# All four key low parts on GpSimd at a batch change, and ptl of bank 0 ahead of the rotary products

**Trace summary.** The page is one execution under the profiler, slowest core; times in us unless marked ns, Lnnn a source line. Parts: engine busy times, 40 slices in busy tenths (PEclk is TensorE's granted clock), DMA queues, the critical chain, the costliest instruction groups (busy, mean ns, idle before and its releaser), DMA issues.

```text
span 2348.0 us, 54471 instructions
## 1 busy us (share of the span) xinstructions
PE 2267.3 (97%) x16695; PEld 2101.3 (89%) x16695; DVE 1790.6 (76%) x4824; ACT 1018.3 (43%) x2265; POOL 983.2 (42%) x1112
## 2 busy tenths in 40 slices
PE   6799999999999999999999999999999999999975
PEld 5799998999999998999989999899999999899974
DVE  7866678777787778777787777877778777866665
ACT  2344444444544445444454444444354344544430
POOL 4323244434534435434454444443453443433325
PEclk9999999999999999999999999999999999999997
DMA  6211124223233223323323323322323322322225
GB/s 218 77 59 66 65 93 127 87 90 116 94 94 118 97 78 124 100 83 115 112 75 119 114 84 96 120 91 92 116 86 102 118 90 85 113 95 86 89 94 165
DMA packets 138769, 237.35 MB, mean 101 GB/s; under 512 B 16144, under 2 KB 91536, under 8 KB 138624
## 3 DMA queue, kind: packets, MB, share of 16 engines
q1 hardware_dynamic: 114000, 153.34, 22.0%
q0 software_dynamic: 16560, 67.51, 7.3%
q10 hardware_dynamic: 8064, 14.68, 1.6%
HBM read 148.01 MB, written 87.47 MB: 100 GB/s over the span
## 4 chain that ended last, share of the span: by engine, by line
PE 87%; DVE 8%; issue 2%; ACT 2%; DMA 1%; POOL 0%; DVEq 0%; POOLq 0%; ACTq 0%; SPq 0%
PE S L1435 38%; PE O L1526 29%; PE W L1512 9%; PE S L1596 3%; PE M L1443 2%; PE M L1435 2%; DVE kl L989 1%; PE S L1577 1%; DVE bank_max L1000 1%; DVE ptl L1011 1%; DVE turned_x L968 1%; PE M L1550 1%; DVE vl L995 0%; DVE turned_x L1124 0%; PE M L1549 0%
## 5 line engine op out<-in xcount | busy, mean ns | idle before, releaser
L1526 PE MATMUL O<-vh,pth 128*128 128x256 f32 x2048 | 586.4, 286 | 9.2 <-DVE ptl L1011 9.2
L1526 PE MATMUL O<-vh,ptl 128*128 128x256 f32 x2048 | 575.5, 281 | 0.0
L1526 PE MATMUL O<-vl,pth 128*128 128x256 f32 x2048 | 574.4, 280 | 0.0
L744 ACT ACTIVATE pth<-W 128x512 fp32r<-128x512 f32 x512 | 293.0, 602 | 539.8 <-PE W L1512 535.8
L1011 DVE TENSOR_TENSOR ptl<-W,pth 128x512 fp32r<-128x512 f32 x512 | 335.1, 684 | 141.0 <-ACT pth L744 140.7
L1435 PE MATMUL S<-kh,qh 128*128 128x512 f32 x1024 | 427.5, 417 | 7.3 <-DVE kl L989 4.4
L1000 DVE TENSOR_REDUCE bank_max<-S 128x1 f32<-128x512 f32 x512 | 337.7, 684 | 110.7 <-PE S L1435 109.3
L1435 PE MATMUL S<-kh,ql 128*128 128x512 f32 x1024 | 406.1, 397 | 0.0
L1435 PE MATMUL S<-kl,qh 128*128 128x512 f32 x1024 | 405.2, 396 | 0.0
L736 ACT ACTIVATE prob<-S,neg_max 128x512 f32<-128x512 f32 x512 | 344.7, 686 | 137.9 <-DVE neg_max L1006 137.9
L1526 PEld LDWEIGHTS O<-vh,pth 128*128 128x128 f32 x2048 | 386.7, 189 | 18.9 <-DVE ptl L1011 12.9
(11 more groups left out here) (290 smaller groups left out, 4625.5 us busy)
## 6 DMA issues: line engine op xcount, KB each, us to landing
taken_rows<-expert_rows SPq DMA_DIRECT2D x116, 386.0 KB, 3.3
q_in<-q_rotated SPq DMA_DIRECT2D x64, 256.0 KB
x<-in_x SPq DMA_DIRECT2D x64, 256.0 KB, 3.1
xa<-in_x SPq DMA_DIRECT2D x61, 256.0 KB, 3.0
y<-in_expert_b SPq DMA_DIRECT2D x116, 128.0 KB, 3.4
q_rotated<-q_rot ACTq DMA_DIRECT2D x56, 256.0 KB, 2.4
cs<-cos_table SPq DMA_DIRECT2D x61, 128.0 KB, 2.5
cs<-sin_table SPq DMA_DIRECT2D x61, 128.0 KB, 2.8
```

The source lines that it names most:

```text
L744: act.activation(pth[:, k % 2, :], W[k % 2][:, :], ACT.Copy).then_inc(p_high, 1)
L1526: last = pe.matmul(O[:, 0:DIM], l_[:, k % 2, js], r_[:, t, :], start=(k == 0 and j == 0 and l_ is pth and r_ is vh), stop=(k == KB - 1 and ...
```

**Old kernel.**

- time, median of 3 runs: 2349.35 us (2348.22 to 2350.14)
- profiled execution: its time / span of its trace: 2350.89 us / 2348.0 us
- TensorE matmul (PE) busy: 2267.3 us, 97%
- VectorE (DVE) busy: 1790.6 us, 76%
- ScalarE (ACT) busy: 1018.3 us, 43%
- GpSimd (POOL) busy: 983.2 us, 42%
- chain that ended last, by engine: PE 87%, DVE 8%, issue 2%, ACT 2%
- rotary product, VectorE, line 968: 684 ns each, 240 of them
- ptl, VectorE, line 1011: 684 ns each, 512 of them

**Task.**

```python
h = _layernorm(x) * (1 + ca) + sa
xq, xk, xv = h @ wq.T, h @ wk.T, h @ wv.T
xq, xk = apply_rotary(xq, cos, sin), apply_rotary(xk, cos, sin)
attn = softmax(xq @ xk.T / sqrt(256))
x = x + ga * ((attn @ xv) @ wo.T)
h = _layernorm(x) * (1 + cb) + sb
# expert of each token: argmax of relu(h @ w1 + b1) @ w2 + b2
x = x + gb * (h @ expert_W[e] + expert_b[e])
```

**Change tried.** GpSimd makes kl of all four banks, bank 1 now ahead of the low part of the router's hidden values (hidl), banks 2 and 3 behind it. VectorE makes none at a batch change (it still makes those of the first batch, in the preparation). In a batch's first step VectorE makes ptl of bank 0 ahead of the two rotary products of the keys (trig_k) and no longer behind them. The semaphore counts follow.

```diff
@@ SyncE, after the last step
             sp.wait_ge(v_split, KB * BATCH)
-            sp.wait_ge(k_split_g, 2 * BATCH)
-            sp.wait_ge(k_split_v, 2 * BATCH)
+            sp.wait_ge(k_split_g, KB * (BATCH - 1))
@@ GpSimd, step
                 if g.A:
                     moments_a(g.nA + 1)
+                if g.split:
+                    split_k(g.b + 1, 1)
                 if g.C:
                     low_part(hidl[:, :], hid[:, :], hidh[:, :], hid_high, hid_low, g.nC + 1)
                 if g.split:
-                    split_k(g.b + 1, 1)
+                    split_k(g.b + 1, 2)
+                    split_k(g.b + 1, 3)
                 if g.D:
                     gate_rows(g)
@@ VectorE, split_k
                 dve.tensor_tensor(kl[:, :, cols], k_stage[:, :, cols], kh[:, :, cols].bitcast(F32), ALU.subtract
-                                  ).then_inc(k_split_g if k < 2 else k_split_v, 1)
+                                  ).then_inc(k_split_v, 1)
@@ VectorE, levels
-                dve.wait_ge(k_split_g, 2 * BATCH)
+                dve.wait_ge(k_split_g, KB * (BATCH - 1))
@@ VectorE, step
                 if g.C:
                     moments_c(g.nC)
+                if g.B and g.first:
+                    prob_low(g.n, 0, 0)
                 if g.A:
                     trig_k(g.nA)
                 if g.B:
-                    prob_low(g.n, 0, 0)
+                    if not g.first:
+                        prob_low(g.n, 0, 0)
                     prob_low(g.n, 0, 1)
@@
                 if g.ahead:
                     max_bank(g.n + 1, 0, 0)
-                if g.split:
-                    split_k(g.b + 1, 2)
                 if g.B:
                     prob_low(g.n, 1, 2)
@@
                     pick_last(0)
-                if g.split:
-                    split_k(g.b + 1, 3)
                 if g.ahead:
@@ TensorE, score
                 if new_batch is not None:
-                    pe.wait_ge(k_split_g if k < 2 else k_split_v, 2 * new_batch + k % 2 + 1)
+                    if new_batch == 0:
+                        pe.wait_ge(k_split_v, k + 1)
+                    else:
+                        pe.wait_ge(k_split_g, KB * (new_batch - 1) + k + 1)
```

**Outcome.** Run time stayed within half a per cent, up by 0.26%.

| | before | after |
|---|---|---|
| median of 9 runs each, same chip | 2349.11 us (2346.52 to 2350.14) | 2354.72 us (2352.44 to 2356.87) |
| ratio, 95% interval | | 1.0026 (1.0016 to 1.0036) |
| span of the profiled execution | 2348.0 us | 2352.3 us |

A forecast was written before the change was run, and what follows sets the result against it. The prediction took TensorE's waits for VectorE at the seven batch changes as the limit: 7 x (0.5 + 0.6) + 6 x 0.8 = 12.5 us, less about 2 us, gave 2338.9 us, range 2334.5 to 2344.5 us.

The forecast's parts named there:

- Without the 1.72 us, hot comes about 1 us earlier.: At each of seven batch changes, VectorE without bank 2's low part delivers hot sooner, removing TensorE's 0.5 us wait.
- All of GpSimd's added work lies off the path.: At the batch changes, GpSimd's idle 3.58 us takes bank 3's 2.38 us; TensorE's 0.6 us kl wait goes, gating hardly touched.
- ptl of bank 0 comes sooner, against a wait of 0.8 us: 6 x 0.8 us.: In the next batch's first step, ptl ahead of two rotary products comes about 1.3 us sooner, saving 0.8 us six times.
- The deduction of 2 us: Taken off the 12.5 us sum for later rotary products and VectorE's remaining work in the first step.
- The way to the other side: GpSimd's subtractions slow VectorE and delay gating, scatter and next tokens' low part: 1 us lost per change, 2356 us; slower 0.04.

**Why the prediction was wrong.**

The prediction took low parts of 1.72 and 1.21 us off VectorE, said that the kernel would be 0.45% faster, and put the time at 2338.9 us; it was 2354.7 us, 0.26% slower than before. The main cause is that a GpSimd instruction that reads SBUF holds up VectorE instructions that read two tensors from SBUF, and that the change put such pairs side by side: cand, a comparison of 16 numbers per partition, took 2.19 us instead of 0.17 at all seven batch changes, which ate the gain, and a pair of row instructions behind the moved ptl took 1.43 us instead of 0.87 in six steps, which cost 2.6 us.

- **"Without the 1.72 us, hot comes about 1 us earlier."** This step failed. hot marks each token's expert; TensorE waits for it, and cand lies on the way to it. VectorE did reach cand 0.9 us earlier, but GpSimd had begun its 2.38 us for kl of bank 3 just before, and cand ended with it. hot came 1.1 us later, and TensorE waited 1.6 us for it, not 0.5. What VectorE was spared was paid back there. That this is the cause, and not that VectorE's work is off the path, is shown by two kernels with the same work on each engine: with bank 2 alone moved to GpSimd and its kl ending 1.1 us after cand began, the kernel took 2349.7 us (no gain); with GpSimd's kl of bank 1 put earlier, so that bank 2 ended before cand, it took 2343.7 us, 0.21% faster.
- **"All of GpSimd's added work lies off the path."** This step failed as well. GpSimd was ready in time, as calculated (15.3 us after the first kl of the change), and TensorE never waited for kl again. But I priced GpSimd by its own idle time only and not by what VectorE does beside it. The trace of the kernel before already had the sign: VectorE's two low parts, of one form, took 1.72 and 1.21 us. The longer one started at 2024.41 us, while GpSimd's kl of bank 1 ran until 2025.05 us. I used the two as if each were the price of its operation. Moving such a collision isn't enough to be rid of it: with bank 3 on GpSimd held back until hot was there, cand took 0.18 us, but two instructions on xa, which VectorE does next, took 3.08 us instead of 1.15, and the kernel took 2349.4 us, no gain.
- **"ptl of bank 0 comes sooner, against a wait of 0.8 us: 6 x 0.8 us."** ptl did come 1.25 us sooner and its wait went, yet this half of the change, run alone, cost 3.6 us (2352.3 against 2348.7 us, ratio 1.0014). TensorE was limited by VectorE up to hxl, the low part of the normalised tokens, so taking one wait away moved it to the next ones (0.4 us for hxl, 0.4 us for row, the layer norm ahead of hxl). And the rotation of the keys on GpSimd, now with one ptl beside it and not two, held the first pair of row instructions (1.43 us, not 0.87). hxl came 0.44 us later in each of six batches, 2.6 us in all. The deduction of 2 us for such effects had the right place and was too small: nothing of the 4.8 us came, and 2.6 us were lost on top.
- **The way to the other side.** The prediction gave 2356 us, near the measured 2354.7, if GpSimd's long subtractions slowed VectorE beside them and delayed gating, scatter and the low part of the next tokens. The first half is what happened. The second is not: the gating began when VectorE's y was there, 1.1 us later because hot was, and GpSimd began the low part of the next tokens 22.6 us after the first kl, as before. The nearness of the number is luck in part: it stood for 1 us lost at each of seven changes, while the step with the change in it ended when it did before, and 2.6 us of the loss came from the order of ptl, which that rival didn't have.
- **What the prediction didn't have.** With all four low parts on GpSimd and the old order the kernel took 2351.1 us against 2348.7 us, though in four of its seven changes the step ended when it did before. In the other three TensorE's granted clock fell to 0.50 (1.2 GHz) for 3.4 us right behind the 1.6 us wait for hot, and the step ended 0.75 us later, 2.2 us in all. With the wait of 0.5 us, as before, it stayed at 1.00 at all seven changes. The mean clock of the whole execution was 0.986 or 0.987 in all eleven executions of this kernel, against 0.988 to 0.991 in the kernel before. That the clock makes up most of this kernel's loss is likely from these figures, but no run isolates it.

The ratios of the two halves multiply to that of the whole, 1.0014 x 1.0012 = 1.0026, but each has an interval of 0.0009 either way, and the traces show that the second half didn't cost the same way in both kernels. In the profiled execution of the full change no clock fell at a change, and its span is 4.3 us longer. Of that, the six batches make 3.3 us (six times 0.44, and one batch 0.6 us longer than the others, for a reason that stays open), and the last change with the tail 1.4 us; the start was 0.4 us shorter. So what is shown is why the forecast gain of 10.5 us didn't come and where 2.6 us of the loss come from. How the other 3 us split stays open: the mean clocks of its nine executions, 0.987 to 0.989, are only a little below those of the kernel before.

The Trainium skill, "SBUF — State Buffer", section "Who interferes with whom", says that a VectorE instruction with two SBUF inputs contends with a GpSimd instruction that reads SBUF, and that such contention is an exclusive lock. It says that a VectorE instruction with at most one SBUF input, outside the two-port modes, does not contend. The traces agree in cand (two SBUF inputs, held for 2.19 and 1.11 us), in best right ahead of it (one input, 0.17 us beside the same kl) and in ptl (one input in PSUM, 0.68 us). xa has one tensor in SBUF and was held; no run here shows in which mode it ran.

**What to carry to other kernels.**

Before moving work from VectorE to GpSimd, lay the two timelines side by side: for the time of each GpSimd instruction, see which VectorE instructions run, and whether they read two tensors from SBUF or are of a form that takes longer in some places than in others. Put long GpSimd instructions beside VectorE instructions that read PSUM, as ptl does; a tiny one on the critical chain can otherwise cost as much as the long one beside it (here 2.19 us of 2.38). Where instructions of one form have different durations, look for a collision before taking the longer one as a price, and where two engines take turns as the limit, one wait removed is worth only the slack to the next.

**What the runs showed of the hardware.**

- A VectorE instruction of 128x16 lasted 2.19 us beside a GpSimd subtraction of 2.38 us and 1.11 us where it met only its last part; with GpSimd idle it lasted 0.17 us. The trace of the kernel before has what looks like the same thing, away from the change: the 128x32 comparison with which VectorE picks the next expert tiles took 1.10 us where the fastest takes 0.19 us, and ended with GpSimd's hxl. VectorE and GpSimd in the last change of before, 2020 to 2050 us:

```profile
2036.05 1.10 DVE L1124 TENSOR_TENSOR turned_x<-pending,top 128x32 f32<-128x32 f32 x1
...
2035.78 1.30 POOL L532 TENSOR_TENSOR hxl<-hmod,hxh 128x512 fp32r<-128x512 f32 x1
```

- A VectorE instruction with one tensor in SBUF can be held too: xa, 128x256 with scalars per partition, two of them 3.08 us beside GpSimd's 2.39 us, and 1.15 us in the other kernels. Even there the first took 0.41 us and the second, beside GpSimd's gating of 0.8 us, 0.83 us.
- It goes the other way too. GpSimd's two additions to y took 2.46 us in the kernel before (from 354.23 us), where VectorE's kl of 1.21 us fell beside them (from 354.89 us), and 1.43 us after the change, where it didn't.
- Where short instructions of both engines meet, both stretch: GpSimd from 0.73 to 0.91 us, VectorE's pairs from 0.87 to 1.35 and from 0.88 to 1.17 us.
- Behind the same wait of 1.6 us TensorE's granted clock fell in three of seven changes of one execution and in none of another. A wait of 1.4 us at nearly the same place did so in none of seven.
